# Gating a selective scan on GpSimd instead of VectorE, by way of a ScalarE copy

## The chip, the cores and the metric

The kernel runs on one core of one Trainium2 chip (trn2). The metric is the device time in microseconds (us) of one launch of the whole layer. All arithmetic named here is in float32.

## The reference, cut to what matters

One Mamba layer over 2 images of 4096 tokens, followed by a mixture of experts. With the batch and the tokens as rows:

```python
xn = layer_norm(x)                       # 512 channels
xin, z = split(xn @ in_proj_w.T, 2)      # 1024 channels each
u = silu(causal_conv4(xin) + conv_b)
dt, B, C = split(u @ x_proj_w.T, [32, 48])        # B, C: 16 states
delta = softplus(dt @ dt_proj_w.T + dt_proj_b)
# for every channel d and state n, along the tokens t:
h[t] = exp(delta[t] * A[d, n]) * h[t-1] + delta[t] * u[t] * B[t, n]
y[t] = sum_n(h[t] * C[t, n]) + u[t] * D_skip[d]
x = x + (y * silu(z)) @ out_proj_w.T     # y * silu(z): "the gate product"
tn = layer_norm(x)
logits = tn @ gate_w.T + gate_b          # 8 experts: "the logits' bias"
# then top 2 of 8 experts with a capacity, each expert a 512-2048-512 gelu MLP
```

## The kernel before, in words

The program has four stages with a barrier of all engines between them. Stage A makes u, silu(z) and B, C, dt and puts them in HBM. Stage B, which the change touches, runs the scan, the gate product, the output projection, the second layer norm and the logits. Stage C routes the tokens, stage D runs the experts. Each engine has its own instruction list, written out by hand, and waits on named semaphores; nothing plans the order at run time.

Stage B works in **groups**. A group is 256 tokens of one image (`TC = 256`); there are 16 steps q times 2 images b, so 32 groups, g = 2q + b. A group has 8 **units** c of 128 channels, and each unit has two halves h of 8 states. A half is a **slot**, s = 2c + h, so a group has 16 slots. Groups 0, 1 and 30, 31 are written out; the 28 between them are a loop over q.

What each engine does for a slot or a unit, in the order in which it stands in its list (`group_b` of each engine):

- **VectorE (DVE)**: `scan(c, h)` (L1432, one scan instruction over 8 states x 257 columns); then `inputs` of the next slot (L1417, a short one, and L1421, 128x2048); between units also `move_du` (L1406), which needs delta*u of the next unit. In odd slots it then does `gate(c-2)` (L1443), which reads y from PSUM and silu(z) from SBUF. In slots 7 and 9 it does the layer-norm statistics of the group before (L1451, L1458), in 13 and 15 `keep_logits` (L1464).
- **ScalarE (ACT)**: `keep_state` of slot s-2 (L858), which waits for that scan; `decays` of slot s (L866, 8 exponentials, which the scan of slot s needs); in even slots `copy_yT(c-2)` (L882, waits for the sums of unit c-2), in odd ones `skip(c)` (L874). Beside these, by the slot tables: `relu_abs` (L829, L833) and `exp_line` (L839, L842) at `ACT_DT`, `square` (L850, L852) at `ACT_SQUARE`, `copy_x1` (L887) at `ACT_X1`, `token_rstd` (L892, L894), `copy_tnT` (L898).
- **GpSimd (POOL)**: in even slots `input_u(c+1)` (L562, delta*u of the next unit); `times_c(s)` (L570, the states times C, which waits for `keep_state(s)`); then the steps of the softplus at `POOL_LOG` (`log_step`, L578, L585, L590), and small work for the second layer norm (`guard_variance` L600, `refine_rstd` L606 to L614, `normalise` L623 and L625).
- **TensorE (PE)**: `turn_back(c-1)` in even slots (L1115), `sums(s)` (L1098, L1103: adds the 8 states up in PSUM by 16 transposing matmuls); and at `PE_DT` the product that delta comes from (L1087), at `PE_OUT` and the slot behind each the output projection of the group before (`out_product`, two parts for each half of the tokens, L1131 and L1136), at `PE_TR` the transposes of the normalised tokens of two groups before (L1145), at `PE_LOGIT` the logits (L1152). One PSUM bank, `misc_ps`, serves all of these but the logits, so each use waits for ScalarE to have read the one before it.
- **SyncE (SP)**: issues the loads and stores. `load_unit(c)` loads u and z of unit c into rings of four, once `gate(c-4)` is done.

The scan of slot m may start once the decays of m, the inputs of m, and the sums of slot m-4 (a ring of four state buffers) are there. y goes by way of PSUM: `sums` leaves y transposed, `copy_yT` takes it to SBUF, `turn_back` turns it back into PSUM, `gate` reads it there.

Of the kernel before, what the change touches and what calls it, by code (L numbers as in the profile page):

```python
# [20 lines left out]
P = 128  # L21
# [55 lines left out]
def metaformer_layer(nc, x, x_tok, ln_w, ln_b, in_wT, conv_w, conv_b, xp_wT, dt_wT, dt_b, A_log, D_skip,  # L77
# [28 lines left out]
    with ExitStack() as ctx:  # L106
# [96 lines left out]
        du_ps = banks[:, 5 * 512 - TC:5 * 512]  # L203
        yT_ps, y_ps = bank[5], bank[6][:, 0:TC]
        lg_ps = bank[6][:, TC:TC + NE]
        misc_ps = bank[7]
# [18 lines left out]
        POOL_EPS = 9  # L225
        ACT_RS = 12
        POOL_NEWTON = 11
        POOL_NORM = (12, 13)
        ACT_TNT = (12, 13)
        DVE_LOGITS = (13, 15)  # L230

# [123 lines left out]
        def _(sp):  # L355
# [77 lines left out]

            def load_unit(q, b, c):
                n = NB * CI * q + CI * b + c
                at_least(sp, sem("B_gated"), n - RING + 1)
                r = c % RING
                for t, d in ((u_t, u_d), (z_t, z_d)):
                    sp.dma_start(t[r], d[c * P:(c + 1) * P, tok(q, b)]).then_inc(sem(f"B_uz_loaded{r}"), 16)

# [17 lines left out]
            def group_b(q, b, first, last):  # L458
                for c in range(CI):
                    load_unit(q, b, c)  # L460
                    if c == 1 and not first_pair(q):
                        store_group(q - 1, b)
                    if c == 2 and not first:
                        load_xt(*before(q, b))
                    if c == 3 and not last_pair(q):
                        load_dt(q + 1, b)
                    if c >= BC_FIRST and not last:
                        load_bc(*after(q, b), c - BC_FIRST)

            for b in range(NB):  # L470
                load_dt(0, b)
            for piece in range(BC_PIECES):
                load_bc(0, 0, piece)
# [39 lines left out]
        def _(pool):  # L513
# [40 lines left out]
            def input_u(q, b, c):  # L554

                n = NB * CI * q + CI * b + c
                r = c % RING
                if c in (0, HC):
                    pool.wait_ge(sem("B_delta_made"), 2 * (2 * q + b) + 1 + c // HC)
                pool.wait_ge(sem(f"B_uz_loaded{r}"), 32 * (q * (NB * CI // RING) + (CI * b + c) // RING + 1))  # L560
                at_least(pool, sem("B_du_moved"), n - 1)
                pool.tensor_tensor(du[c % 2], delta[b][:, c, :], u_t[r], ALU.mult).then_inc(sem("B_du"), 1)  # L562
# [10 lines left out]
            def log_step(q, b, i, k):  # L573
# [12 lines left out]
                else:  # L586
                    pool.wait_ge(sem("B_square_used"), len(LOG_SQUARES) * (g2 + 1))
                    pool.wait_ge(sem("B_relu"), 2 * (g2 + 1))
                    o = delta[b][:, i * HC:(i + 1) * HC, :].rearrange("p c t -> p (c t)")
                    pool.tensor_tensor(o, o, sp_l, ALU.add).then_inc(sem("B_delta_made"), 1)  # L590

            def mean_of(a):
# [34 lines left out]
            def group_b(q, b, first, last):  # L627
                for c in range(CI):
                    for h in range(2):
# [11 lines left out]
                        if not first:  # L641
# [4 lines left out]
                            if s in POOL_NORM:  # L646
                                normalise(*before(q, b), POOL_NORM.index(s))

            for i in range(2):
# [8 lines left out]
            for b in range(NB):  # L658
                group_b(STEPS - 1, b, False, b == 1)
            guard_variance(STEPS - 1, 1)  # L660
            refine_rstd(STEPS - 1, 1)
            for a in range(TT):
                normalise(STEPS - 1, 1, a)
            barrier(pool)

# [75 lines left out]
        def _(act):  # L741
# [135 lines left out]
            def copy_yT(q, b, c):  # L877
# [4 lines left out]
                act.activation(yT, yT_ps[:, 0:TT * P], ACT.Copy).then_inc(sem("B_yT_copied"), 1)  # L882

            def copy_x1(q, b, a):

# [10 lines left out]
            def copy_tnT(q, b, a):  # L896
                act.wait_ge(sem("B_transposed"), TT * (2 * q + b) + a + 1)
                act.activation(tnT, misc_ps, ACT.Copy).then_inc(sem("B_tnT"), 1)  # L898

            def group_b(q, b, first, last):  # L900
                for c in range(CI):
                    for h in range(2):
# [12 lines left out]
                        else:  # L915
                            skip(q, b, c)
                        if not first:
                            if s in ACT_X1:
# [29 lines left out]
            for c in (CI - 2, CI - 1):  # L948
                copy_yT(STEPS - 1, 1, c)
            for a in range(TT):  # L950
                copy_tnT(STEPS - 1, 0, a)
            for a in range(TT):
                copy_x1(STEPS - 1, 1, a)
            token_rstd(STEPS - 1, 1)
            for a in range(TT):
                copy_tnT(STEPS - 1, 1, a)
            barrier(act)

# [51 lines left out]
        def _(pe):  # L1010
# [65 lines left out]
            def dt_product(q, b, r):  # L1076

                g = 2 * q + b
                if r == 0:
                    pe.wait_ge(sem(f"B_dt_loaded{b}"), 16 * (q + 1))  # L1080
                else:
                    pe.wait_ge(sem("B_abs"), 4 * g + r)
                if r == 2:
# [72 lines left out]
            def group_b(q, b, first, last):  # L1156
                g = 2 * q + b
                for c in range(CI):
                    for h in range(2):
# [15 lines left out]
                        if not first_pair(q) and s in PE_TR:  # L1175
                            if PE_TR.index(s) == 0:
                                if last:
                                    pe.wait_ge(sem("B_x1_copied"), TT * g)
                                else:
                                    pe.wait_ge(sem("B_abs"), 4 * (g + 2))  # L1180
                            transpose_tn(q - 1, b, PE_TR.index(s))

# [11 lines left out]
            for a in range(TT):  # L1194
                transpose_tn(STEPS - 1, 0, a)
                pe.wait_ge(sem("B_logits_kept"), TT * (2 * STEPS - 2) + a)
                logit(STEPS - 1, 0, a)
# [3 lines left out]
            for a in range(TT):  # L1201
                transpose_tn(STEPS - 1, 1, a)
                pe.wait_ge(sem("B_logits_kept"), TT * (2 * STEPS - 1) + a)
                logit(STEPS - 1, 1, a)
# [96 lines left out]
        def _(dve):  # L1301
# [132 lines left out]

            def gate(q, b, c):

                n = NB * CI * q + CI * b + c
                dve.wait_ge(sem("B_y_ready"), n + 1)
                if c == 0:
                    at_least(dve, sem("B_out_done"), TT * (2 * q + b - 1))  # L1440
                if c == HC:
                    at_least(dve, sem("B_out_done"), TT * (2 * q + b))
# [16 lines left out]

            def keep_logits(q, b, a):  # L1460
                t = TT * (2 * q + b) + a
                dve.wait_ge(sem("B_logits_done"), t + 1)
                j0 = (q * TT + (b * (L // P) + a)) * NE
                dve.tensor_tensor(logits[:, bass.ds(j0, NE)], lg_ps, gate_bb, ALU.add)\  # L1464
                    .then_inc(sem("B_logits_kept"), 1)

            def group_b(q, b, first, last):
                for c in range(CI):
                    for h in range(2):
# [10 lines left out]
                        if not first_pair(q) and s in DVE_LOGITS:  # L1480
                            keep_logits(q - 1, b, DVE_LOGITS.index(s))
                        if h == 1:
                            if c >= 2:
                                gate(q, b, c - 2)
                            elif not first:
                                gate(*before(q, b), CI - 2 + c)
                        if not first and s in DVE_STATS:
# [11 lines left out]
            for b in range(NB):  # L1499
                group_b(STEPS - 1, b, False, b == 1)  # L1500
            for c in (CI - 2, CI - 1):
                gate(STEPS - 1, 1, c)
            for a in range(TT):
                keep_logits(STEPS - 1, 0, a)
            for a in range(TT):
                statistics(STEPS - 1, 1, a)
            aggregate(STEPS - 1, 1)
            for a in range(TT):
                keep_logits(STEPS - 1, 1, a)
            barrier(dve)  # L1510
# [301 lines left out]
```

## Time and profile before

| | us |
|---|---|
| median of 3 runs | 6914.42 (6912.19 to 6920.11) |
| the profiled execution | 6913.23 |
| its span, first to last instruction | 6911.5 |
| busy in the span: PE, DVE, ACT, POOL | 5140.1, 5023.2, 3634.7, 3594.1 |
| mean granted TensorE clock | 0.847 of full speed |

The span divides by what the engines do: stage A to about 1.0 ms, stage B from there to about 4.83 ms, then C and D. In the page's 40 slices VectorE is at 9 tenths or more from the eighth to the 27th, in stage B, and GpSimd at 8 tenths; TensorE is at 9 tenths or more in stage D. So the numbers of the whole span say little on stage B, and the rows further down are of that stage alone.

### The profile page before, as it was taken

How to read it: one execution, taken by the hardware profiler on the slowest of the kernel's cores; microseconds unless marked ns; L12 is line 12 of the kernel's file. 1: busy time of each engine (PE TensorE's matmuls, PEld its weight loads, DVE VectorE, ACT ScalarE, POOL GpSimd, SP SyncE). 2: the span in 40 equal slices, each digit the busy share in tenths (PEclk: the TensorE clock that was granted, in tenths of full speed). 3: DMA queues.
4: the chain of work that ended last, by engine and by line, in shares of the span. 5: the costliest groups of instructions: out<-in, count | busy, mean ns of one | idle time of the engine just before them, and what ended most of it. 6: DMA issues, size and time to landing. Idle time of an engine off the chain costs nothing.

```text
span 6911.5 us, 81954 instructions
## 1 busy us (share of the span) xinstructions
PE 5140.1 (74%) x27178; PEld 4223.1 (61%) x27178; DVE 5023.2 (73%) x4107; ACT 3634.7 (53%) x7638; POOL 3594.1 (52%) x1671
## 2 busy tenths in 40 slices
PE   6999974666666656576656566665189999999999
PEld 5666653455545554555445445554078898889888
DVE  5666648999999999999999999997843223322332
ACT  3333336767676767777777777773013333333332
POOL 1111117888888888888888888885201111111111
PEclk9999986777787778777877777777599999999999
DMA  2222232222222222222222222221102112211220
GB/s 88 94 93 87 93 111 51 67 68 67 69 69 68 70 63 71 63 73 64 73 64 70 60 75 63 75 63 43 43 19 70 46 48 75 73 45 48 75 70 7
DMA packets 385307, 454.72 MB, mean 66 GB/s; under 512 B 30387, under 2 KB 312115, under 8 KB 384530
## 3 DMA queue, kind: packets, MB, share of 16 engines
q1 hardware_dynamic: 364946, 414.84, 21.0%
q0 software_dynamic: 20096, 36.68, 2.8%
q8 instruction: 126, 2.06, 0.1%
q14 instruction: 139, 1.14, 0.1%
HBM read 332.12 MB, written 122.88 MB: 66 GB/s over the span
## 4 chain that ended last, share of the span: by engine, by line
PE 28%; issue 19%; DVE 18%; POOL 17%; DMA 1%; POOLq 0%; DVEq 0%; SPq 0%; ACT 0%; ACTq 0%
POOL buffer L570 9%; DVE banks L1421 8%; DVE buffer L1432 6%; PE banks L1276 4%; PE banks L1258 4%; PE banks L1277 4%; PE banks L1278 4%; PE banks L1260 4%; PE banks L1259 4%; POOL buffer L585 3%; POOL buffer L562 2%; DMA buffer<-z_d 1%; POOL buffer L578 1%; POOL buffer L590 1%; POOL buffer L623 1%
## 5 line engine op out<-in xcount | busy, mean ns | idle before, releaser
L570 POOL TENSOR_TENSOR buffer<-buffer 128x2048 f32<-128x2048 f32 x512 | 2135.8, 4173 | 427.3 <-ACT buffer L858 407.5
L1432 DVE TENSOR_TENSOR_SCAN buffer<-buffer,banks 128x2056 f32<-128x2056 f32 x512 | 2268.6, 4431 | 30.1 <-DVE banks L1421 6.2
L866 ACT ACTIVATE buffer<-buffer 128x256 f32<-128x256 f32 x4096 | 1685.2, 495 | 3.2 <-issue 2.6
L1103 PE MATMUL banks<-buffer 128*128 128x128 f32 x8192 | 1372.6, 340 | 101.6 <-POOL buffer L570 101.0
L1103 PEld LDWEIGHTS banks<-buffer 128*128 128x128 f32 x8192 | 1296.4, 182 | 176.4 <-POOL buffer L570 121.0
L1421 DVE TENSOR_TENSOR banks<-banks,buffer 128x2048 f32<-128x2048 f32 x512 | 1174.8, 2295 | 0.3 <-issue 0.2
L1115 PE MATMUL banks<-buffer 128*128 128x128 f32 x512 | 161.3, 414 | 1196.3 <-DVE buffer L1443 1191.8
L715 POOL DMA_INDIRECT out_dram<-buffer x80 | 130.4, 1630 | 1584.0 <-DVE buffer L1737 1213.1
L980 ACT ACTIVATE buffer<-banks,buffer 128x256 f32<-128x256 f32 (+1 forms) x640 | 296.2, 465 | 1198.5 <-PE banks L1260 1198.4
L1115 PEld LDWEIGHTS banks<-buffer 128*128 128x128 f32 x512 | 69.0, 189 | 1314.2 <-DVE buffer L1443 1250.8
L1258 PE MATMUL banks<-buffer 128*128 128x256 f32 (+1 forms) x2560 | 713.9, 279 | 3.9 <-issue 2.4
L1260 PE MATMUL banks<-buffer 128*128 128x256 f32 (+1 forms) x2560 | 713.3, 279 | 0.0
L1259 PE MATMUL banks<-buffer 128*128 128x256 f32 (+1 forms) x2560 | 712.6, 278 | 0.0
L1713 DVE TENSOR_TENSOR buffer<-buffer 128x512 fp32r<-128x512 f32 (+1 forms) x320 | 215.2, 673 | 654.9 <-ACT buffer L984 654.9
L1276 PE MATMUL banks<-buffer 128*128 128x512 f32 (+1 forms) x1280 | 508.4, 397 | 0.0
L1278 PE MATMUL banks<-buffer 128*128 128x512 f32 (+1 forms) x1280 | 505.1, 395 | 0.0
L1277 PE MATMUL banks<-buffer 128*128 128x512 f32 (+1 forms) x1280 | 505.0, 395 | 0.0
L1733 DVE TENSOR_TENSOR buffer<-banks,buffer 128x512 f32<-128x512 f32 x80 | 55.2, 690 | 610.9 <-PE banks L1278 610.9
L1258 PEld LDWEIGHTS banks<-buffer 128*128 128x128 f32 x2560 | 483.7, 189 | 6.5 <-issue 2.6
L1259 PEld LDWEIGHTS banks<-buffer 128*128 128x128 f32 x2560 | 483.7, 189 | 1.7
L1260 PEld LDWEIGHTS banks<-buffer 128*128 128x128 f32 x2560 | 484.4, 189 | 0.0
L531 POOL TENSOR_TENSOR buffer<-buffer 128x1024 f32<-128x1024 f32 x32 | 76.9, 2402 | 767.3 <-PE banks L1037 329.4
(199 smaller groups left out, 9123.5 us busy)
## 6 DMA issues: line engine op xcount, KB each, us to landing
buffer<-xdbl_d SPq DMA_DIRECT2D x256, 384.0 KB, 7.0
buffer<-in_w SPq DMA_DIRECT2D x64, 1024.0 KB, 7.6
z_d<-buffer SPq DMA_DIRECT2D x32, 1024.0 KB, 6.2
u_d<-buffer SPq DMA_DIRECT2D x32, 1024.0 KB, 6.0
buffer<-xdbl_d SPq DMA_DIRECT2D x128, 256.0 KB, 4.6
buffer<-u_d SPq DMA_DIRECT2D x256, 128.0 KB, 2.1
buffer<-z_d SPq DMA_DIRECT2D x256, 128.0 KB, 2.1
buffer<-in_x SPq DMA_DIRECT2D x32, 512.0 KB, 4.6
```

The lines of the kernel that those rows point to most:

```text
L570: pool.tensor_tensor(hv, hv, Crep[b][:, h * HN:(h + 1) * HN, :], ALU.mult)\
L866: ins = act.activation(seg(dA[h])[:, n, 1:SEG], delta[b][:, c, :], ACT.Exp, scale=A_neg[:, c * NS + h * HN + n:c * NS + h * HN + n + 1])
L980: act.activation(h_lo[:, h, 0:n], up_ps[h % 3][:, 0:n], ACT.Gelu, bias=b1_s[:, h:h + 1]).then_inc(sem("D_gelu"), 1)
L1103: ins = pe.matmul(yT_ps[:, a * P:(a + 1) * P], seg(hb[(2 * c + h) % 4])[:, k, 1 + a * P:1 + (a + 1) * P], ident, start=False, stop=(h == 1 ...
L1258: pe.matmul(o, hi, x_hi_r[xb][:, kk, 0:n], start=(kk == 0), stop=False)
L1259: pe.matmul(o, hi, x_lo_r[xb][:, kk, 0:n], start=False, stop=False)
L1260: ins = pe.matmul(o, lo, x_hi_r[xb][:, kk, 0:n], start=False, stop=(kk == KD - 1))
L1276: pe.matmul(ps, hi, w2_hi_r[:, h, :], start=(h == 0), stop=False)
L1277: pe.matmul(ps, hi, w2_lo_r[:, h, :], start=False, stop=False)
L1278: ins = pe.matmul(ps, lo, w2_hi_r[:, h, :], start=False, stop=(h == HM - 1))
L1421: dve.tensor_tensor(dbu[:, :, 1:SEG], du_ps.rearrange("p (o t) -> p o t", o=1).broadcast_to([P, HN, TC]), Brep[b][:, h * HN:(h + 1) * HN, ...
L1432: dve.tensor_tensor_scan(hb[(2 * c + h) % 4], dA[h], banks[:, 0:HN * SEG], 0.0, ALU.mult, ALU.add)\
```

## The change

Nine things change, all in stage B.

1. `gate` moves from VectorE to GpSimd. GpSimd reads y from a new SBUF buffer `y_sb` (two of them), into which ScalarE copies it from PSUM (`copy_y`). On GpSimd it stands in even slots behind `times_c` and the small work of the slot; `copy_y(c-2)` stands in ScalarE's odd slots behind `skip(c)`.
2. `keep_logits` moves to GpSimd too. The 8 columns of logits lie beside y in the same PSUM bank, and for units 1 and 2 `copy_y` takes 264 columns instead of 256.
3. `turn_back` on TensorE waits for ScalarE's copy of y instead of VectorE's gate.
4. u and z have a semaphore each. z of unit c is loaded once `gate(c-4)` is done, u of unit c+1 once the first sums of unit c-3 are done; both are issued by SyncE in one list.
5. The output projection goes from TensorE's slots 2 to 5 to 4 to 7, the products for delta from 0, 1, 6, 7 to 0, 1, 8, 9, the transposes of the tokens from 8, 10 to 2, 3 and the logits from 10, 12 to 4, 6.
6. ScalarE's `relu_abs` goes from slots 3, 4, 10, 11 to 3, 4, 11, 12, its squares from 5, 7, 9, 11, 13, 15 to 5, 7, 9, 12, 14, 15, `copy_x1` from 7, 9 to 8, 10, `copy_tnT` from 12, 13 to 5, 7.
7. The softplus steps on GpSimd go from 3, 4, 6, 8, 8, 10, 10, 12, 14, 14 to 3, 4, 6, 8, 8, 11, 11, 13, 15, 15, and the small work one slot later.
8. The statistics on VectorE go from the odd slots 7, 9 to the even slots 8, 10.
9. The first part of an output projection waits for both `copy_tnT` of the group before it, and the second transpose's copy for the first logits.

```diff
+        y_sb = [arena.take(TC + NE) for _ in range(2)]
...
-        PE_DT = (0, 1, 6, 7)
-        PE_OUT = (2, 4)
-        PE_TR = (8, 10)
-        PE_LOGIT = (10, 12)
-        ACT_DT = (3, 4, 10, 11)
-        ACT_SQUARE = (5, 7, 9, 11, 13, 15)
-        POOL_LOG = (3, 4, 6, 8, 8, 10, 10, 12, 14, 14)
+        PE_DT = (0, 1, 8, 9)
+        PE_TR = (2, 3)
+        PE_LOGIT = (4, 6)
+        LOGIT_C = (1, 2)
+        PE_OUT = (4, 6)
+        ACT_DT = (3, 4, 11, 12)
+        ACT_SQUARE = (5, 7, 9, 12, 14, 15)
+        POOL_LOG = (3, 4, 6, 8, 8, 11, 11, 13, 15, 15)
...
-        ACT_X1 = (7, 9)
-        DVE_STATS = (7, 9)
+        ACT_X1 = (8, 10)
+        DVE_STATS = (8, 10)
...
-        POOL_NORM = (12, 13)
-        ACT_TNT = (12, 13)
-        DVE_LOGITS = (13, 15)
+        POOL_NORM = (13, 14)
+        ACT_TNT = (5, 7)
...
+            def gate(q, b, c):                       # on GpSimd
+                n = NB * CI * q + CI * b + c
+                r = c % RING
+                pool.wait_ge(sem("B_y_moved"), n + 1)
+                pool.wait_ge(sem(f"B_z_loaded{r}"), 16 * (q * (NB * CI // RING) + (CI * b + c) // RING + 1))
...
+                pool.tensor_tensor(yg[b][c], y_sb[c % 2][:, 0:TC], z_t[r], ALU.mult).then_inc(sem("B_gated"), 1)
...
+            def copy_y(q, b, c):                     # on ScalarE
+                n = NB * CI * q + CI * b + c
+                act.wait_ge(sem("B_y_ready"), n + 1)
+                at_least(act, sem("B_gated"), n - 1)
...
+                act.activation(y_sb[c % 2][:, 0:cols], y_lg_ps[:, 0:cols], ACT.Copy).then_inc(sem("B_y_moved"), 1)
...
             def turn_back(q, b, c):
-                at_least(pe, sem("B_gated"), n)
+                at_least(pe, sem("B_y_moved"), n)
...
                     if a == 0:
                         pe.wait_ge(sem("B_gated"), CI * (g + 1))
-                        if not isinstance(g, int) or g < 2 * STEPS - 2:
+                        if isinstance(g, int) and g == 0:
                             pe.wait_ge(sem("B_abs"), 4 * (g + 2) + 2)
+                        else:
+                            pe.wait_ge(sem("B_tnT"), TT * g)
...
-                dve.tensor_tensor(yg[b][c], y_ps, z_t[c % RING], ALU.mult).then_inc(sem("B_gated"), 1)
```

At the end of stage B, where no loop covers it, the last two gates go the same way, and the last four logits are copied by ScalarE (`copy_lg`) before GpSimd adds the bias.

## Rows read from the trace of the kernel before

**Rows 1.** Busy time by window: the loop of stage B (us, busy and count per engine, TensorE's clock, DMA).
```profile
1282.00:4557.00 3275.00, 2072.83 (x10204) 1675.89 (x10203) 3223.23 (x1967) 2344.67 (x5336) 2817.64 (x1236) 0.76 0.26 68
```
**Rows 2.** Waits in the same window: who waited for whom, total us, times, longest.
```profile
PE banks L1115 <- DVE buffer L1443: 1029.9, 215, 9.6
...
POOL buffer L570 <- ACT buffer L858: 352.4, 194, 4.3
...
POOL buffer L562 <- DMA buffer<-z_d: 77.5, 68, 2.7
```
**Rows 3.** Groups of VectorE's instructions in stage B: count, busy us, mean ns, idle before.
```profile
L1443 DVE TENSOR_TENSOR buffer<-banks,buffer 128x256 f32<-128x256 f32 x249 | 102.7, 413 | 6.7 <-PE banks L1115 6.7
```
**Rows 4.** VectorE in order of time: start us, duration us; the last row opens group 30.
```profile
3040.24 4.42 DVE L1432 TENSOR_TENSOR_SCAN buffer<-buffer,banks 128x2056 f32<-128x2056 f32 x1
...
3054.58 4.43 DVE L1432 TENSOR_TENSOR_SCAN buffer<-buffer,banks 128x2056 f32<-128x2056 f32 x1
...
3059.22 2.29 DVE L1421 TENSOR_TENSOR banks<-banks,buffer 128x2048 f32<-128x2048 f32 x1
3061.59 4.44 DVE L1432 TENSOR_TENSOR_SCAN buffer<-buffer,banks 128x2056 f32<-128x2056 f32 x1
3065.95 0.41 DVE L1406 TENSOR_TENSOR banks<-banks,buffer 128x256 f32<-128x256 f32 x1
...
3066.39 2.30 DVE L1421 TENSOR_TENSOR banks<-banks,buffer 128x2048 f32<-128x2048 f32 x1
3068.60 0.41 DVE L1443 TENSOR_TENSOR buffer<-banks,buffer 128x256 f32<-128x256 f32 x1
3068.93 4.42 DVE L1432 TENSOR_TENSOR_SCAN buffer<-buffer,banks 128x2056 f32<-128x2056 f32 x1
...
4556.45 4.42 DVE L1432 TENSOR_TENSOR_SCAN buffer<-buffer,banks 128x2056 f32<-128x2056 f32 x1
```
**Rows 5.** Groups of GpSimd's instructions in stage B, columns as in rows 3.
```profile
L562 POOL TENSOR_TENSOR buffer<-buffer 128x256 f32<-128x256 f32 x245 | 179.0, 731 | 90.0 <-DMA buffer<-z_d 88.3 <-issue 1.4
...
L623 POOL TENSOR_TENSOR buffer<-buffer 128x512 f32<-128x512 f32 x64 | 66.6, 1041 | 0.1
...
L606 POOL TENSOR_TENSOR buffer<-buffer 128x2 f32<-128x2 f32 x32 | 6.4, 199 | 0.5 <-ACT buffer L894 0.5
```
**Rows 6.** GpSimd in order of time, in brackets the idle time before and who ended it.
```profile
3047.89 0.73 POOL L562 TENSOR_TENSOR buffer<-buffer 128x256 f32<-128x256 f32 x1
...
3107.09 2.34 POOL L585 TENSOR_TENSOR buffer<-buffer 128x1024 f32<-128x1024 f32 x1
...
3111.90 4.18 POOL L570 TENSOR_TENSOR buffer<-buffer 128x2048 f32<-128x2048 f32 x1
```
**Rows 7.** ScalarE in order of time, slots 4 and 5 of a group.
```profile
3065.30 0.58 ACT L829 ACTIVATE buffer<-banks 128x512 f32<-128x512 f32 x1
...
3068.54 0.20 ACT L858 ACTIVATE buffer<-buffer 128x8 f32<-128x8 f32 x1
...
3072.24 1.13 ACT L850 ACTIVATE buffer<-buffer 128x1024 f32<-128x1024 f32 x1
...
3074.47 0.20 ACT L858 ACTIVATE buffer<-buffer 128x8 f32<-128x8 f32 x1
```
**Rows 8.** TensorE in order of time: slots 2, 3 and 7 of a group, and stage B's end.
```profile
3069.97 3.62 PE L1103 MATMUL banks<-buffer 128*128 128x128 f32 x16
3073.39 3.77 PE L1131 MATMUL banks<-buffer 128*128 128x512 f32 x8
...
3078.74 3.60 PE L1131 MATMUL banks<-buffer 128*128 128x512 f32 x8
3082.18 1.02 PE L1136 MATMUL banks<-buffer 128*128 128x512 f32 x2
...
3107.36 1.63 PE L1087 MATMUL banks<-buffer 33*128 33x256 f32 x4 [2.67 <-ACT buffer L833]
...
4801.14 8.66 PE L1131 MATMUL banks<-buffer 128*128 128x512 f32 x16
```

More of the change, by code:

```diff
@@ L204, in metaformer_layer @@
         yT_ps, y_ps = bank[5], bank[6][:, 0:TC]
+        y_lg_ps = bank[6][:, 0:TC + NE]
         lg_ps = bank[6][:, TC:TC + NE]
@@ L459, in group_b @@
                 for c in range(CI):
-                    load_unit(q, b, c)
+                    load_z(q, b, c)
+                    if c < CI - 1:
+                        load_u(q, b, c + 1)
+                    elif not last:
+                        load_u(*after(q, b), 0)
                     if c == 1 and not first_pair(q):
@@ L471, in _ @@
                 load_dt(0, b)
+            load_u(0, 0, 0)
             for piece in range(BC_PIECES):
@@ L590, in log_step, with keep_logits @@
                     pool.tensor_tensor(o, o, sp_l, ALU.add).then_inc(sem("B_delta_made"), 1)
+            def gate(q, b, c):
+                n = NB * CI * q + CI * b + c
+                r = c % RING
+                pool.wait_ge(sem("B_y_moved"), n + 1)
+                pool.wait_ge(sem(f"B_z_loaded{r}"), 16 * (q * (NB * CI // RING) + (CI * b + c) // RING + 1))
+                if c == 0:
+                    at_least(pool, sem("B_out_done"), TT * (2 * q + b - 1))
+                if c == HC:
+                    at_least(pool, sem("B_out_done"), TT * (2 * q + b))
+                pool.tensor_tensor(yg[b][c], y_sb[c % 2][:, 0:TC], z_t[r], ALU.mult).then_inc(sem("B_gated"), 1)
+            def keep_logits(q, b, a, source):
+                j0 = (q * TT + (b * (L // P) + a)) * NE
+                pool.tensor_tensor(logits[:, bass.ds(j0, NE)], source[:, TC:TC + NE], gate_bb, ALU.add)\
+                    .then_inc(sem("B_logits_kept"), 1)
             def mean_of(a):
@@ L647, in group_b @@
                                 normalise(*before(q, b), POOL_NORM.index(s))
+                        if h == 0:
+                            if c >= 2:
+                                gate(q, b, c - 2)
+                                if c - 2 in LOGIT_C and not first_pair(q):
+                                    keep_logits(q - 1, b, LOGIT_C.index(c - 2), y_sb[c % 2])
+                            elif not first:
+                                gate(*before(q, b), CI - 2 + c)
             for i in range(2):
@@ L659, in _ @@
                 group_b(STEPS - 1, b, False, b == 1)
+            gate(STEPS - 1, 1, CI - 2)
+            gate(STEPS - 1, 1, CI - 1)
+            for a in range(TT):
+                pool.wait_ge(sem("B_lg_moved"), a + 1)
+                keep_logits(STEPS - 1, 0, a, y_sb[0])
             guard_variance(STEPS - 1, 1)
@@ L663, in _ @@
                 normalise(STEPS - 1, 1, a)
+            for a in range(TT):
+                pool.wait_ge(sem("B_lg_moved"), TT + a + 1)
+                keep_logits(STEPS - 1, 1, a, y_sb[0])
             barrier(pool)
@@ L882, in copy_yT, with copy_lg @@
                 act.activation(yT, yT_ps[:, 0:TT * P], ACT.Copy).then_inc(sem("B_yT_copied"), 1)
+            def copy_y(q, b, c):
+                n = NB * CI * q + CI * b + c
+                act.wait_ge(sem("B_y_ready"), n + 1)
+                at_least(act, sem("B_gated"), n - 1)
+                cols = TC
+                if c in LOGIT_C and not first_pair(q):
+                    act.wait_ge(sem("B_logits_done"), TT * (2 * (q - 1) + b) + LOGIT_C.index(c) + 1)
+                    cols += NE
+                if c - 2 in LOGIT_C and not first_pair(q):
+                    act.wait_ge(sem("B_logits_kept"), TT * (2 * (q - 1) + b) + LOGIT_C.index(c - 2) + 1)
+                act.activation(y_sb[c % 2][:, 0:cols], y_lg_ps[:, 0:cols], ACT.Copy).then_inc(sem("B_y_moved"), 1)
+            def copy_lg(k):
+                act.wait_ge(sem("B_logits_done"), TT * (2 * STEPS - 2) + k + 1)
+                act.wait_ge(sem("B_logits_kept"), TT * (2 * STEPS - 2) + k)
+                if k == 0:
+                    act.wait_ge(sem("B_gated"), CI * NB * STEPS)
+                act.activation(y_sb[0][:, TC:TC + NE], lg_ps, ACT.Copy).then_inc(sem("B_lg_moved"), 1)
             def copy_x1(q, b, a):
@@ L916, in group_b @@
                             skip(q, b, c)
+                            if c >= 2:
+                                copy_y(q, b, c - 2)
+                            elif not first:
+                                copy_y(*before(q, b), CI - 2 + c)
                         if not first:
@@ L949, in _ @@
                 copy_yT(STEPS - 1, 1, c)
+                copy_y(STEPS - 1, 1, c)
             for a in range(TT):
                 copy_tnT(STEPS - 1, 0, a)
+                copy_lg(a)
             for a in range(TT):
@@ L956, in _ @@
                 copy_tnT(STEPS - 1, 1, a)
+                copy_lg(TT + a)
             barrier(act)
@@ L1176, in group_b @@
                             if PE_TR.index(s) == 0:
[L1177 to L1180, printed above, removed]
+                                pe.wait_ge(sem("B_abs"), 4 * (g + 1) + (0 if last else 2))
                             transpose_tn(q - 1, b, PE_TR.index(s))
@@ L1479, in group_b @@
                             inputs(*after(q, b), 0, 0)
[L1480 to L1486, printed above, removed]
                         if not first and s in DVE_STATS:
@@ L1500, in _ @@
                 group_b(STEPS - 1, b, False, b == 1)
[L1501 to L1504, printed above, removed]
             for a in range(TT):
@@ L1507, in _ @@
             aggregate(STEPS - 1, 1)
-            for a in range(TT):
-                keep_logits(STEPS - 1, 1, a)
             barrier(dve)
```

40 lines of the change are left out of this document (15 added, 25 removed).

## The prediction, made before the changed kernel was run

> **What bounds the kernel now.** The first view to read is the 40 slices of the page: the change touches stage B alone, and there VectorE stands at 9 tenths or more throughout. The second is the busy time of the loop of stage B by window [rows 1]: of 3275 us VectorE is busy 3223 (98%), GpSimd 2818 (86%), ScalarE 2345 (72%), TensorE 2073 (63%). GpSimd looks as if it had 14% to spare. The third view is the list of waits of that window [rows 2]: TensorE waits 1030 us for VectorE's gate, GpSimd 352 us for ScalarE's `keep_state`, 78 us for the load of u. No wait of VectorE is in it to speak of. So VectorE's own list sets the time of a group: from the scan that opens a group at 3040.24 to the one that opens the group 13 later at 4556.45 is 1516.2 us, 116.6 a group [rows 4]. What the change is worth is read from VectorE's order of time, and whether it can be had from that of GpSimd.
>
> **What VectorE saves.** The gate lasts 0.413 us [rows 3], 256 times, but not all of it is on the path. In an even slot, which has no gate, the scan follows 2.37 us after the start of the inputs (3059.22 to 3061.59); in an odd one, with a gate between, 2.54 (3066.39 to 3068.93) [rows 4]. The inputs free the engine after 2.21 (3068.60), so a scan without a gate waits 0.16 for its own inputs, and the gate fills that. It costs 0.17, not 0.41. Eight gates give 1.4 us a group. In slots 7 and 9 the statistics stand behind the gate; moved to even slots they fill that wait themselves, so there the full 0.33 between gate and scan goes: 2 x 0.16 = 0.3 more. The two logit additions give some 0.1 together (an estimate: they too stand ahead of the gate, and are thirty times smaller). A group of VectorE alone thus takes 116.6 - 1.8 = 114.8 us.
>
> **What GpSimd and ScalarE gain.** GpSimd has now 8 gates of the shape of `input_u`, 0.73 each with 0.69 from one to the next [rows 5], 5.5 us a group, and 0.3 of logits. ScalarE has 8 copies of 256 columns, 0.3 to 0.4 each (an estimate: L829 copies twice as many in 0.58 [rows 7]), 3 us a group. Summed up this fits: GpSimd goes from about 100 to 106 of 114.8 us. But GpSimd is not free when it likes: it waits for `keep_state`, and this stands in ScalarE's list behind work that waits for TensorE, which waits for GpSimd. So I follow one group by its slots, in us from its first scan. Scans start 7.0 (even to odd) and 7.2 (odd to even) apart, and 0.4 and 0.9 more behind slots 8 and 10 with the statistics, so scans 5, 7, 9, 11, 15 start at 35.4, 49.6, 64.2, 79.3, 107.7, and each ends 4.5 later.
>
> Slot 7. ScalarE begins it as scan 5 ends, 39.9. `keep_state`, decays and `skip` take 3.7 (3068.54 to 3072.24), the new copy 0.3, the square 2.2 (3072.24 to 3074.47) [rows 7], `copy_tnT` 0.5: 46.6. Only then may the first part of the output projection start, by the change's new wait. TensorE has stood idle for some 3 us before it. Such a part takes 3.6 when TensorE was busy before (with the sums behind it 5.35, 3073.39 to 3078.74), but at the end of stage B, after idle time, 16 of the same products took 8.66 where twice 3.6 would be 7.2 [rows 8]: I take 3.6 + 1.5 = 5.1, to 51.8. The sums of slot 5 stand behind (5.35 - 3.6 = 1.75), then the second part, 4.46 (3078.74 to 3083.20): 58.0. `copy_x1` in ScalarE's slot 8 waits for this, so slot 9 and with it `keep_state` of 7 begin at 58.5, though scan 7 ended at 54.1. In the kernel before, `copy_x1` stands four slots behind the projection's part, now three.
>
> GpSimd therefore has `times_c` of 7 from 58.8 to 62.9. ScalarE's slot 9 ends at 58.5 + 3.7 + 0.3 + 2.2 = 64.7, `times_c` of 8 runs from 65.0 to 69.1, then come two log steps, 4.8 (3107.09 to 3111.90 [rows 6]), the gate 0.7, and `times_c` of 9 to 78.8. TensorE idles again, so the sums of 9 take 3.4 (3069.97 to 3073.39) and the product for delta behind them 1.6 [rows 8]: 83.9. ScalarE's slot 12 waits for it, and has then `relu_abs` and `exp_line`, 3.24 (3065.30 to 3068.54), and, new in this slot, a square of 2.2: 89.3. Scan 11 ended at 83.8. `times_c` of 11 starts at 89.6, 5.5 late.
>
> From there GpSimd has no gap: 5 `times_c` at 4.12, 2 double log steps at 4.8, one at 2.3, 2 `normalise` at 2.1, 3 `input_u` and 2 gates at 0.69, and 1.3 for the five small ones (0.2 and a wait each) [rows 5, 6] make 41.5, and it delivers delta*u of unit 1 of the next group at 131.1. VectorE asks for it 4.4 (3061.59 to 3065.95 [rows 4]) after scan 1 of that group began, 114.8 + 7.0 + 4.4 = 126.2. In the kernel before it was there 3.0 early: ready at 3047.89 + 0.7 = 3048.6, wanted at 3040.24 + 11.4 = 3051.6 [rows 4, 6]. The gates and the later log steps take these 3 us and 4.9 more, which VectorE stands still, part of it already ahead of `input_u` of 7 and of 0. The next group begins as late for all engines, so this repeats.
>
> A group then takes 114.8 + 4.9 = 119.7, 3.1 more than before. It holds for groups 2 to 29 of the loop and for 30, 29 in all: +90 us. Groups 0, 1 and 31 lack part of the work and keep their gain, -3 together. Behind the last scan nothing covers the copy (0.3) and the slower gate (0.73 against 0.41, twice), and the logits take a copy each: +1.5. The sum is +88 on the profiled execution's 6913, 7001; the median of the runs shown is 1 us above that execution, so 7002.
>
> **Costed at nothing.** The copy of y ends in ScalarE's slot 2c+1, a slot before GpSimd's gate asks; TensorE's `turn_back` is released some 3 us earlier than by VectorE's gate, which is good for the sums of slot 0, and no more, since it still waits for `copy_yT`. Loads: SyncE issues as many as before. u of a unit is issued behind the z of the unit before, which waits for the gate four back on GpSimd; that is three slots, 21 us, ahead of its use, so GpSimd's 78 us of waiting for u go. This gives nothing, as `keep_state` comes later than u in those slots. If that cover were gone it would cost at most what it did, 78 us over 28 groups, of which VectorE felt none.
>
> A rule of the Trainium skill speaks against the change: GPSIMD Engine Reference, "When to use GPSIMD", puts elementwise work on VectorE, as GpSimd is about 2x slower with two inputs. The trace has 0.73 against 0.41, 1.8x; by a factor of two the two gates in the chain of 41.5 would cost 0.2 more, 6 us over the run. By the rule alone each move loses 0.3 to 0.4 of engine time to save 0.17 on the path.
>
> **Rivals.** (a) The cover holds and VectorE stays the bound. Then 31 groups save up to 1.8 and the end costs 1.5: -54, 6860. For it: GpSimd's 86%, and a margin of 3 us now. Against: even if nothing waits for TensorE, ScalarE's slot 12 takes 3.6 + 1.0 + 2.2 + 2.2 = 9.0 from 75.9, to 84.9, past the end of scan 11, and with `times_c` of 11 at 85.2 the sum of 41.5 still comes to 126.7, half a us late. This ends on the other side; it decides if `times_c` of 11 starts before 86.5, where the stall is 1.8 and eats the gain exactly. (b) In between: TensorE is at its high clock in the first part (3.6 and not 5.1) and elsewhere waits overlap better, so the stall is 1.3 to 2.3: within 14 us of before. At 3.6 alone the stall is 3.4 and the time 6958. (c) The low clock lasts longer (the window's mean is 0.76 [rows 1]): the first part takes twice 3.6 at half the clock, 2.1 more, a stall of 7, +150, 7063 and above.
>
> **How the numbers follow.** The stall of GpSimd's chain as worked out has 0.58, with 6945 to 7055 as its own range (stalls of 3 to 6.7). (a) has 0.19, (b) 0.09, (c) 0.08, and 0.06 is for a time between (b) and the forecast. The range 6880 to 7060 leaves out the best part of (a), about 0.12, and most of (c). A measurement of this kernel can tell 0.2% (14 us) from no change. Faster by more than that: 0.21; within: 0.08; slower: 0.71.
>
> **What would show it.** Right: in stage B VectorE waits at L1406 (`move_du`) for GpSimd's `input_u`, in three places a group, some 5 us in all; its share of the loop falls to about 96%; GpSimd waits 4 to 5 us for `keep_state` in slots 7 and 11; groups are 119 to 120 apart; the even and odd scans follow their inputs by the same 2.37. Wrong: no idle time of VectorE in the loop and groups 114.8 apart (the stall is not there), or a stall with another releaser than GpSimd's `input_u` (decays of ScalarE, or the sums of slot m-4).

## The result and the profile after

The changed kernel takes 7061.0 us (median of 4 runs, 7058.2 to 7064.2), the kernel before 6917.3 beside it; the ratio is 1.0207, 95% interval 1.019 to 1.0225. It is slower by 144 us, where the forecast of 7002 means 85 to 88: slower was right, the size was not, and the time lies 1 us beyond the upper end of the range.

The busy time of the changed kernel by window, its loop of stage B, answers to [rows 1] (columns: us, then PE, PEld, DVE, ACT, POOL busy, clock, DMA):

```profile
1282.00:4697.00 3415.00, 2192.71 (x10210) 1712.51 (x10210) 3170.60 (x1685) 2403.32 (x5567) 2977.77 (x1519) 0.72 0.26 65
```

VectorE was busy 98% of the loop and is now 93%; GpSimd went from 86% to 87% only: it has more to do, in a longer time. No engine is at its limit. The waits of the same window answer to [rows 2]:

```profile
PE banks L1176 <- POOL buffer L582: 859.0, 200, 7.7
POOL buffer L582 <- ACT buffer L902: 410.5, 156, 5.9
...
ACT buffer L873 <- PE banks L1160: 235.1, 57, 7.3
ACT buffer L894 <- POOL buffer L597: 220.9, 57, 6.9
ACT buffer L952 <- PE banks L1211: 169.6, 56, 3.9
DVE banks L1478 <- POOL buffer L574: 139.5, 84, 2.2
...
DVE buffer L1504 <- ACT buffer L910: 40.2, 35, 1.9
```

The new row is VectorE's: `move_du` (L1478) waits 139.5 us for GpSimd's `input_u` (L574), 84 times in 28 groups, three a group; and the scan (L1504) waits 40.2 us for ScalarE's decays (L910). The others close a ring: TensorE's sums (L1176) wait for GpSimd's `times_c` (L582), GpSimd for ScalarE's `keep_state` (L902), ScalarE for TensorE's products (L1160, L1211), and, for its square (L894), for GpSimd's log step. The wait for the load of u is gone from the list.

VectorE in order of time, where group 17 begins and ends (the first row opens group 2, the last group 31), beside [rows 4] (a row with a bracket is one that VectorE stood idle before, for so long and for whom):

```profile
1287.69 4.44 DVE L1504 TENSOR_TENSOR_SCAN buffer<-buffer,banks 128x2056 f32<-128x2056 f32 x1
...
3108.26 0.43 DVE L1478 TENSOR_TENSOR banks<-banks,buffer 128x256 f32<-128x256 f32 x1 [0.97 <-POOL buffer L574]
...
3111.13 4.44 DVE L1504 TENSOR_TENSOR_SCAN buffer<-buffer,banks 128x2056 f32<-128x2056 f32 x1
...
3124.82 0.43 DVE L1478 TENSOR_TENSOR banks<-banks,buffer 128x256 f32<-128x256 f32 x1 [2.22 <-POOL buffer L574]
...
3207.50 4.44 DVE L1504 TENSOR_TENSOR_SCAN buffer<-buffer,banks 128x2056 f32<-128x2056 f32 x1 [0.47 <-ACT buffer L910]
3214.07 0.43 DVE L1478 TENSOR_TENSOR banks<-banks,buffer 128x256 f32<-128x256 f32 x1 [2.13 <-POOL buffer L574]
...
3233.78 4.44 DVE L1504 TENSOR_TENSOR_SCAN buffer<-buffer,banks 128x2056 f32<-128x2056 f32 x1 [1.66 <-ACT buffer L910]
...
4814.21 4.44 DVE L1504 TENSOR_TENSOR_SCAN buffer<-buffer,banks 128x2056 f32<-128x2056 f32 x1 [0.20 <-ACT buffer L910]
```

The stalls for `input_u` stand in slots 15, 1 and 13, where the prediction put them, and over groups 2 to 30 they come to 5.0 us a group, the 4.9 that it forecast. But 1.4 us a group of idle time stand elsewhere, ahead of the scans of slot 13 and, in the even groups 4 to 28, of slot 0, where VectorE waits for ScalarE's decays: that releaser the prediction had named as a sign of being wrong. All idle time together is 6.6 us a group.

The 29 groups from 1287.69 to 4814.21 take 121.60 us each. In the kernel before they take 116.66, from the rows that open its groups 2 and 31:

```profile
1290.29 4.43 DVE L1432 TENSOR_TENSOR_SCAN buffer<-buffer,banks 128x2056 f32<-128x2056 f32 x1
...
4673.49 4.42 DVE L1432 TENSOR_TENSOR_SCAN buffer<-buffer,banks 128x2056 f32<-128x2056 f32 x1
```

So 29 * 4.94 = 143 of the 144 us are here.

### The profile page after: what moved, and what is told of

Same layout as the page of the kernel before. It is cut to its first block, busy times and chain, and to the rows that moved or that the text cites. A ratio compares the mean times of both kernels' runs of the same rounds, so it can differ in the third digit from the quotient of the medians.

```text
span 7057.3 us, 82941 instructions
## 1 busy us (share of the span) xinstructions
PE 5280.4 (75%) x27178; PEld 4269.2 (60%) x27178; DVE 4961.8 (70%) x3787; ACT 3699.7 (52%) x7898; POOL 3774.4 (53%) x1991
## 4 chain that ended last, share of the span: by engine, by line
POOL 32%; PE 27%; issue 20%; DVE 5%; POOLq 1%; ACT 0%; DVEq 0%; DMA 0%; ACTq 0%
POOL buffer L582 20%; POOL buffer L597 5%; PE banks L1348 4%; PE banks L1330 4%; PE banks L1332 4%; PE banks L1349 4%; PE banks L1350 4%; PE banks L1331 4%; POOL buffer L614 2%; POOL buffer L590 2%; POOL buffer L574 2%; DVE buffer L1504 1%; DVE banks L1493 1%; POOL buffer L652 1%; PE banks L1313 0%
## 5 line engine op out<-in xcount | busy, mean ns | idle before, releaser
L582 POOL TENSOR_TENSOR buffer<-buffer 128x2048 f32<-128x2048 f32 x512 | 2134.6, 4169 | 488.6 <-ACT buffer L902 475.4
L1504 DVE TENSOR_TENSOR_SCAN buffer<-buffer,banks 128x2056 f32<-128x2056 f32 x512 | 2271.1, 4436 | 88.5 <-ACT buffer L910 40.4
L1176 PE MATMUL banks<-buffer 128*128 128x128 f32 x8192 | 1515.8, 363 | 987.7 <-POOL buffer L582 984.8
L1176 PEld LDWEIGHTS banks<-buffer 128*128 128x128 f32 x8192 | 1383.5, 193 | 1121.8 <-POOL buffer L582 1075.4
L910 ACT ACTIVATE buffer<-buffer 128x256 f32<-128x256 f32 x4096 | 1684.5, 496 | 0.0
L1206 PE MATMUL banks<-buffer 128*128 128x512 f32 x1024 | 524.3, 661 | 93.3 <-ACT buffer L965 92.6
L1109 PE MATMUL banks<-buffer 128*128 128x512 f32 x1024 | 425.5, 415 | 61.2 <-ACT buffer L806 36.8
```

The lines of the kernel that those rows point to most:

```text
L582: pool.tensor_tensor(hv, hv, Crep[b][:, h * HN:(h + 1) * HN, :], ALU.mult)\
L910: ins = act.activation(seg(dA[h])[:, n, 1:SEG], delta[b][:, c, :], ACT.Exp, scale=A_neg[:, c * NS + h * HN + n:c * NS + h * HN + n + 1])
L1176: ins = pe.matmul(yT_ps[:, a * P:(a + 1) * P], seg(hb[(2 * c + h) % 4])[:, k, 1 + a * P:1 + (a + 1) * P], ident, start=False, stop=(h == 1 ...
L1206: ins = pe.matmul(misc_ps, yg[b][c][:, a * P:(a + 1) * P], out_w[:, c, :], start=(c == 0), stop=False)
L1504: dve.tensor_tensor_scan(hb[(2 * c + h) % 4], dA[h], banks[:, 0:HN * SEG], 0.0, ALU.mult, ALU.add)\
```

## The experiments

Theory S: ScalarE's slots 8 and 12 wait for TensorE's products because of the new slots, so GpSimd's chain from `times_c` of slot 11 starts late and ends with `input_u` of unit 1 after VectorE wants it. Rival L: GpSimd has not the time for the gates, whatever the slots. "A group" below is the mean over groups 2 to 30, taken as above.

**The gate's move alone.** All slot tables and the waits for `misc_ps` as before; gate, logits, the copy of y and the separate loads as changed. In the diffs of this part a minus line is the changed kernel and a plus line the run, if nothing else is said.

```diff
-        PE_DT = (0, 1, 8, 9)
-        PE_TR = (2, 3)
-        PE_LOGIT = (4, 6)
-        LOGIT_C = (1, 2)
-        PE_OUT = (4, 6)
+        PE_DT = (0, 1, 6, 7)
+        PE_OUT = (2, 4)
+        PE_TR = (8, 10)
+        PE_LOGIT = (10, 12)
+        LOGIT_C = (4, 5)
...
-        ACT_X1 = (8, 10)
+        ACT_X1 = (7, 9)
```

> The changed kernel with all slot tables and the waits for misc_ps as in the kernel before; only gate and logits are on GpSimd, the copy of y on ScalarE, u and z apart. Theory S (the slots make ScalarE's slots 8 and 12 wait for TensorE, and that is what delays GpSimd's chain): before, delta*u of unit 1 came 3.0 us early; two gates (1.4 us) and the logits (0.2) stand in the chain now, so 1.4 us of margin is left, VectorE does not wait, groups take 114.8 us, and the time is 6917 - 29*1.8 = about 6865. Rival L (the load of the gates on GpSimd is what it cannot take, whatever the slots): VectorE waits for input_u as in the changed kernel, groups of 118 or more, 6960 or above.

Measured: 6867.7 us, ratio 0.9929 (0.9914 to 0.9944), 47 us faster than the kernel before and 3 us from theory S. VectorE in order of time, groups 2 and 31 opening and one unit without a gate:

```profile
1291.68 4.44 DVE L1503 TENSOR_TENSOR_SCAN buffer<-buffer,banks 128x2056 f32<-128x2056 f32 x1
...
3023.99 4.44 DVE L1503 TENSOR_TENSOR_SCAN buffer<-buffer,banks 128x2056 f32<-128x2056 f32 x1
3028.35 0.41 DVE L1477 TENSOR_TENSOR banks<-banks,buffer 128x256 f32<-128x256 f32 x1
3028.66 0.17 DVE L1488 TENSOR_TENSOR banks<-banks,buffer 128x8 f32<-128x8 f32 x1
3028.79 2.30 DVE L1492 TENSOR_TENSOR banks<-banks,buffer 128x2048 f32<-128x2048 f32 x1
3031.18 4.44 DVE L1503 TENSOR_TENSOR_SCAN buffer<-buffer,banks 128x2056 f32<-128x2056 f32 x1
...
4627.89 4.44 DVE L1503 TENSOR_TENSOR_SCAN buffer<-buffer,banks 128x2056 f32<-128x2056 f32 x1 [0.20 <-DVE banks L1492]
```

A group takes 115.04 us, and `move_du` waits for nothing. From the odd slot's inputs to its scan it is 2.39 us (3028.79 to 3031.18), where it is 2.54 with the gate [rows 4]. The scan-to-scan time of that slot is 7.19 instead of 7.34. So the gates on GpSimd cost the kernel nothing that shows, and rival L falls, though GpSimd is busier than in the changed kernel, 2967.64 of 3220.30 us or 92% (columns as above):

```profile
1291.70:4512.00 3220.30, 2153.21 (x10192) 1655.34 (x10191) 3152.35 (x1680) 2405.59 (x5545) 2967.64 (x1512) 0.75 0.26 69
```

115.04 is what VectorE takes alone; the changed kernel's stall is 121.60 - 115.04 = 6.6 us a group.

**The slots alone.** The changed kernel's slots, waits and loads, with gate and logits on VectorE:

```diff
-                pool.tensor_tensor(yg[b][c], y_sb[c % 2][:, 0:TC], z_t[r], ALU.mult).then_inc(sem("B_gated"), 1)
+                dve.tensor_tensor(yg[b][c], y_ps, z_t[c % RING], ALU.mult).then_inc(sem("B_gated"), 1)
```

> The other half: the changed kernel's slots, waits and loads, with gate and logits back on VectorE (logits in its slots 7 and 9) and no copy of y. Theory S: copy_x1 still holds ScalarE's slot 9 back, slot 12 still holds three jobs, times_c of 11 starts near 88.6 us of the group and the chain behind it is 41.5 - 1.4 = 40.1 us, to 128.7; VectorE (116.3 a group) wants it at 127.7: a stall of 1.0 and more with the loop's edge, groups of 117.3 to 118, 6935 to 6960. Rival L: without the gates' load no stall, 116.3 a group, 6907 to 6917.

Measured: 6999.6 us, ratio 1.012 (1.0105 to 1.0136). The slots cost 85 us without any gate on GpSimd: theory S and not L, but 40 us above the upper end of what I expected. TensorE's and ScalarE's rows of group 19, whose first scan is at 3325.72, show a part of the reason:

```profile
3370.41 0.69 PE L1127 MATMUL banks<-buffer 128*128 128x128 f32 x2 [7.18 <-DVE buffer L1455]
```
```profile
3386.63 0.60 ACT L898 ACTIVATE buffer<-banks 128x512 f32<-128x512 f32 x1 [3.91 <-PE banks L1150]
```

`turn_back` of slot 4 waits again for VectorE's gate (L1455), and the logits, the sums and the projection stand behind it, so `copy_x1` (L898) comes 60.9 us into the group (59.2 to 61.0 over the groups of the loop), about as late as in the changed kernel (58.6 to 61.9), where the wait for `copy_tnT` holds it. I had taken the 58.0 of the prediction for this kernel too. Another part stands behind the jump of the loop, where VectorE waits 21.5 us in all for ScalarE's decays. How the 40 us divide was not measured, and as this kernel is held by a wait that the changed one has not, its 85 us are not a share of the 144. On these slots moving the gate costs another 61 us, on the old ones it saves 47.

**The gate made twice.** Is it the load or the chain?

```diff
+                at_least(pool, sem("B_gated"), n)
+                pool.tensor_tensor(spare, y_sb[c % 2][:, 0:TC], z_t[r], ALU.mult)
                 pool.tensor_tensor(yg[b][c], y_sb[c % 2][:, 0:TC], z_t[r], ALU.mult).then_inc(sem("B_gated"), 1)
```

> The changed kernel with every gate product made twice on GpSimd, first into a spare buffer: 0.69 us more per unit, nothing else. Theory C (what counts is the chain from times_c of 11 to input_u of unit 1, plus the path to times_c of 9 that feeds it): of the eight gates only those of slots 12 and 14 stand in the chain and that of slot 8 in the path, 3 * 0.69 = 2.1 us a group, +60: 7120. Rival L (GpSimd's load sets the group): all eight count, 5.5 us a group, +160: 7220.

Measured: 7132.3 us, ratio 1.0312 (1.0295 to 1.033), 71 us above the changed kernel. Eight gates would be 160, three 60: about three and a half count, a little more than expected. GpSimd is on the path in part of the group only.

**The two heads of the chain.** `copy_tnT` of the second half in ScalarE's slot 6, the square of slot 12 in 13 (its log step in GpSimd's slot 12), and both:

```diff
-        ACT_TNT = (5, 7)
+        ACT_TNT = (5, 6)
```
```diff
-        ACT_SQUARE = (5, 7, 9, 12, 14, 15)
-        POOL_LOG = (3, 4, 6, 8, 8, 11, 11, 13, 15, 15)
+        ACT_SQUARE = (5, 7, 9, 13, 14, 15)
+        POOL_LOG = (3, 4, 6, 8, 8, 11, 12, 13, 15, 15)
```

> The changed kernel with ScalarE's second copy_tnT in slot 6 instead of 7 (ACT_TNT = 5, 6). Theory C: the output projection's first part may then start behind the sums of slot 4, at 46.5 us of the group instead of 49.2, and at a higher clock, copy_x1 comes 3.6 us earlier, and so does times_c of 11: the stall of 6.6 us a group falls by 3.6 to 3.9, 105 to 113 us, to 6948 to 6956. Rival: the wait in slot 8 is absorbed on the way and slot 12 alone sets times_c of 11: 7050 to 7061.

> The changed kernel with the square that stands in ScalarE's slot 12 moved to 13, and the log step that uses it in GpSimd's slot 12 instead of 11. Theory C: keep_state of 11 comes 2.2 us earlier, GpSimd's work behind it is the same, so the stall falls by 2.2 us a group, 64 us: 6997. Rival: the square is late in slot 13 as well and the log step waits for it, no gain: 7050 to 7061.

> Both of the last two. Theory C: 6.1 us of the 6.6 of stall go, groups of 115.3 to 115.8 us: 6880 to 6895, with everything else of the changed kernel kept. Rival: the two do not add up, since one wait takes the other's place: 6940 or above.

Measured: 6948.9 us (1.0046, 1.003 to 1.0063), 7011.0 (1.0133, 1.0116 to 1.015) and 6896.8 (0.997, 0.9958 to 0.9983). The first gives 112 us where 105 to 113 were expected, the second 50 of 64, both together 164, where 166 to 181 were expected. Two jobs of ScalarE, one a slot earlier and one a slot later with the log step that uses it, turn a loss of 144 us into a gain of 21, with all the rest of the change in place. TensorE, in the changed kernel and then with `copy_tnT` in slot 6:

```profile
3160.31 5.37 PE L1206 MATMUL banks<-buffer 128*128 128x512 f32 x8 [2.73 <-ACT buffer L965]
```
```profile
3092.89 3.06 PE L1176 MATMUL banks<-buffer 128*128 128x128 f32 x16
3095.78 3.60 PE L1206 MATMUL banks<-buffer 128*128 128x512 f32 x8
```

The first part of the projection lasts 5.37 us behind 2.73 us of idle time and 3.60 directly behind the sums. TensorE's granted clock was 0.68 of full speed in the first stretch and 1.00 in the second. So the wait costs its own length, and here 1.8 us of the products behind it.

**The loop's jump.** The changed kernel's stall in slot 0, 1.7 us for the decays, comes in the even groups 4 to 28, behind each of the 13 jumps back of the loop, which holds two groups. Three runs with longer rounds; `k` is 2 steps (6 jumps back) on the changed kernel, 7 steps (one) on it and on the run with both jobs moved:

```diff
-            with act.Fori(1, STEPS - 1) as q:
-                for b in range(NB):
-                    group_b(q, b, False, False)
+            with act.Fori(0, (STEPS - 2) // k) as j:
+                for r in range(1, k + 1):
+                    for b in range(NB):
+                        group_b(k * j + r, b, False, False)
```

> The changed kernel with the loop of stage B holding two steps (four groups) per round on all engines, so 7 loop edges instead of 14; nothing else differs. Theory E (at the edge ScalarE loses some 1.5 us of issue in a slot that is on the path, seen as 1.7 us of VectorE's wait for decays in slot 0 of every even group): half of these go, 7 * 1.7 = 12 us, 7049. Rival: the 1.7 us belongs to even groups by the schedule, not by the loop's jump: 7061, with the wait in every even group still.

> The changed kernel with seven steps per round of the loop, so that two rounds are left and 1 jump stands between them instead of 13 (plus the way in). Theory E2 (a jump costs ScalarE 1.4 us of issue in a slot that is on the path; with two groups between jumps half of it is paid back by another wait, with more groups between them the rest of the stall is that of groups without a jump, 121.1): 29 * (121.6 - 121.1) = 14 us, 7047. Rival: the waits in slot 0 cost nothing at all, as the run with 7 edges was only 3 us faster: 7058 to 7061.

> The run with copy_tnT in slot 6 and the square in slot 13, with seven steps per round. There 14 of 28 groups, those behind a jump, still showed a stall of 1.9 us in slot 1 and the others none. Theory E2: the stall is the jump's, 12 of 14 go, 12 * 1.9 = 23 us: 6874. Rival: it belongs to even groups by the schedule: 6897 as before.

Measured: 7057.8 (1.0207, 1.0193 to 1.022), 7052.1 (1.0193, 1.0179 to 1.0207) and 6883.4 (0.9953, 0.9939 to 0.9966). ScalarE in the second of them, as it passes from group 14 to 15, where there is no jump, and from 15 to 16, where there is one:

```profile
2867.66 1.15 ACT L898 ACTIVATE buffer<-buffer 128x1024 f32<-128x1024 f32 x1
2868.71 0.20 ACT L904 ACTIVATE buffer<-buffer 128x8 f32<-128x8 f32 x1
...
2988.94 1.15 ACT L898 ACTIVATE buffer<-buffer 128x1024 f32<-128x1024 f32 x1
2991.59 0.21 ACT L904 ACTIVATE buffer<-buffer 128x8 f32<-128x8 f32 x1 [1.51 <-issue]
```

The idle time is the jump's: 1.5 us in which ScalarE has nothing to wait for. VectorE's stall in slot 0 goes with it: 13 of them in the changed kernel, 6 with rounds of two steps, one with rounds of seven, so it does not belong to even groups by their schedule. But taking 7 of 13 jumps away gave 3 us and not the 12 I expected, and that is no gain that shows: the kernel before ran 3 us faster beside this run too, and the ratios are the same. In the trace VectorE's stalls for the decays of slot 0 fall by 12 us and those for `input_u` grow by 10: the next stall takes the place. With all but one jump gone it is 9 us (6 if each is set against the kernel before beside it), against 14 expected, a group taking 121.24 instead of 121.60. Where the other two stalls are gone too, the same step gives 13 us (10 against the kernel before); the 23 expected for it were too many, as smaller waits came up in groups that had had none. Gains of this size are near what such comparisons resolve; the times of the groups in the traces, 0.36 us shorter in the one pair and 116.07 against 115.75 in the other, agree with them.

## Why the prediction was right and wrong, step by step

**VectorE saves 0.17 us a gate, 1.8 a group.** Right in kind and 0.2 too high: 0.15 a gate (2.54 to 2.39), and 116.66 - 115.04 = 1.6 a group. A test of its own, on the kernel before (the minus lines here): VectorE's gate cut in two halves, one behind the inputs of each slot, and the logits' bias in slots 12 and 14.

```diff
-                        if h == 1:
-                            if c >= 2:
-                                gate(q, b, c - 2)
+                        if c >= 2:
+                            gate(q, b, c - 2, h)
```

> The kernel before with VectorE's gate cut in two halves of 128 columns, one behind the inputs of each slot (the logits' bias in slots 12 and 14). Theory B (a scan waits 0.16 us for its own inputs, and what stands between fills that): a half takes some 0.19 us from start to start, 0.03 more than the wait it fills, so a unit pays 0.06 instead of 0.17 and the kernel gains 256 * 0.11 = 28 us, 6889. Rival: the wait is not there in the way the rows read, and two halves cost more fixed time than one whole: 6917 or up to 6940.

Measured: 6884.7 us, ratio 0.9959 (0.9946 to 0.9973), 30 us faster, with as much arithmetic and 256 more instructions. The scan-to-scan time of an even slot grows by 0.02 us, that of an odd one falls by 0.15. An even slot's inputs, half gate and scan:

```profile
3070.00 2.29 DVE L1421 TENSOR_TENSOR banks<-banks,buffer 128x2048 f32<-128x2048 f32 x1
3072.20 0.28 DVE L1445 TENSOR_TENSOR buffer<-banks,buffer 128x128 f32<-128x128 f32 x1
3072.39 4.43 DVE L1432 TENSOR_TENSOR_SCAN buffer<-buffer,banks 128x2056 f32<-128x2056 f32 x1
```

**The path to `times_c` of 11.** The steps of the prediction against group 17, in us from its first scan (3111.13), and against the mean of groups 3 to 29. The prediction's numbers have 2.2 added, the stall of slot 1, which lies ahead of all of them. ScalarE and GpSimd in group 17:

```profile
3171.76 0.60 ACT L952 ACTIVATE buffer<-banks 128x512 f32<-128x512 f32 x1 [3.91 <-PE banks L1211]
...
3198.50 0.60 ACT L873 ACTIVATE buffer<-banks 128x512 f32<-128x512 f32 x1 [1.62 <-PE banks L1160]
...
3203.98 0.20 ACT L902 ACTIVATE buffer<-buffer 128x8 f32<-128x8 f32 x1
...
3230.23 0.21 ACT L902 ACTIVATE buffer<-buffer 128x8 f32<-128x8 f32 x1 [1.44 <-issue]
```
```profile
3188.55 4.18 POOL L582 TENSOR_TENSOR buffer<-buffer 128x2048 f32<-128x2048 f32 x1
...
3204.26 4.16 POOL L582 TENSOR_TENSOR buffer<-buffer 128x2048 f32<-128x2048 f32 x1 [5.89 <-ACT buffer L902]
...
3230.52 4.17 POOL L582 TENSOR_TENSOR buffer<-buffer 128x2048 f32<-128x2048 f32 x1 [1.30 <-ACT buffer L902]
...
3246.41 0.72 POOL L574 TENSOR_TENSOR buffer<-buffer 128x256 f32<-128x256 f32 x1
```

| step | predicted + 2.2 | group 17 | mean of 3 to 29 |
|---|---|---|---|
| first part of the projection starts | 48.8 | 49.2 | 49.0 |
| `copy_x1` | 60.2 | 60.6 | 60.7 |
| `times_c` of 9 starts | 76.9 | 77.4 | 77.5 |
| product for delta read by ScalarE | 86.1 | 87.4 | 87.1 |
| `keep_state` of 11 | 91.5 | 92.9 | 92.6 |
| `times_c` of 11 starts | 91.8 | 93.1 | 92.9 |
| `input_u` of unit 1 of the next group is ready | 133.3 | 136.0 | 135.1 |

The order was right in each of these. **Two terms of the path were mis-sized.** The first part of the projection was taken at 5.1 us and takes 5.6 in the mean (3.7 to 6.7 in the groups whose eight products are all recorded): half a us by `copy_x1`. And the sums and the product behind `times_c` of 9 were taken at 3.4 + 1.6 = 5.0 us. In group 17 they take 5.7, TensorE having idled 5.32 us before them:

```profile
3192.79 3.68 PE L1176 MATMUL banks<-buffer 128*128 128x128 f32 x16 [5.32 <-POOL buffer L582]
3196.39 2.07 PE L1160 MATMUL banks<-buffer 33*128 33x256 f32 x4
```

The granted clock of this stretch was 0.50. The row that the product's 1.6 was read from [rows 8] had 0.65, while that of the sums had 0.50 already, so most of the 0.7 us is the product, 2.07 instead of 1.63. In the mean of the groups this term is 0.4 us too small. In sum `times_c` of 11 starts 1.1 us later than forecast, 1.3 in group 17.

**"From there GpSimd has no gap."** This step failed. The work of the chain was sized well: in group 17 from 93.1 to 136.0 is 42.9 us, of which 1.30 is idle, so 41.6 of work, where 41.5 was summed up. But at the jump of the loop, every second group, ScalarE's `keep_state` of 14 is late by its 1.44 us of issue, and `times_c` of 14 waits for it: 0.7 us in the mean of the groups. I had no term for it. In the kernel before the jump does not show, as ScalarE waits there for the scan of slot 14 anyway:

```profile
3147.18 0.22 ACT L858 ACTIVATE buffer<-buffer 128x8 f32<-128x8 f32 x1 [1.68 <-DVE buffer L1432]
```

**The sum.** The forecast's group of 119.7 us, 1.1 of the path and 0.7 of the gap make 121.5, and 121.60 was measured. That the waits for `input_u` alone came to the forecast's 4.9 is in part luck: the chain was later than forecast, and VectorE paid the rest in its waits for the decays, which stand behind the same late `keep_state` on ScalarE. The run with one jump left agrees on the second only in kind: there `input_u` is ready with the gap gone, but `times_c` of 11 starts 0.3 later, so 0.4 us a group are gained and not 0.7. Why the first part of the projection and the product are slower in some groups than in others no run takes apart.

**The range.** The forecast's own range was for stalls of 3 to 6.7 us, and the stall was 6.6, inside it. With that stall the prediction's sum gives some 7051 us. What carried the time past 7060 is VectorE's own time, 115.0 us a group instead of 114.8 (7 us), and the kernel before, which was 3 us slower beside the changed one than when the forecast was made. Rival (c), a longer low clock in the first part, had a stall of 7 and 7063. That is close to the time, but only some 0.5 us a group of its cause was there, so it is not what happened.

**The signs.** VectorE does wait at `move_du` in three places, 5.0 us in all, and the scans follow their inputs by 2.39 us, as forecast. GpSimd waits 3.9 us for `keep_state` in slot 7 and 5.6 in slot 11, where 4 to 5 were named, VectorE's share is 93% and not 96, and groups are 121.6 apart and not 119 to 120.

**Costed at nothing.** The copy of y and the earlier `turn_back` did cost nothing, as the run with old slots shows; TensorE's 1030 us of waiting for the gate [rows 2] were worth nothing where they did not stand ahead of ScalarE's work. The load of u is no longer waited for, and that gave nothing by itself.

**The rule of the Trainium skill** (GPSIMD Engine Reference, "When to use GPSIMD": elementwise work with two inputs on VectorE, GpSimd about 2x slower). The gate takes 0.73 us on GpSimd and 0.41 on VectorE, 1.8x, so the trace agrees on the instruction. It does not decide the kernel: with the old slots the gate on the slower engine makes the whole 47 us faster, since VectorE is the one without idle time. The rival that GpSimd's cover holds (6860, chance 0.19) is what the gate's move does alone; the slots took it away.

## What to carry to other kernels

Before work is moved to an engine with idle time, follow one period of it slot by slot and ask which delivery the bound engine takes from it, with what margin; the busy share did not tell (GpSimd at 92% was harmless here with one table of slots, at 87%, with the same work in a longer time, it stalled VectorE with another). Change the place of the work and the order of the rest in separate versions: the move alone was the best kernel of this study, 47 us faster, and with the new order on top it was 193 us slower than that. Where a list has no margin left, count what hides in margins, such as products that take longer behind idle time, or the jump of a loop.

## What the runs showed of the hardware

- A scan of VectorE that waits for the inputs instruction right before it started 0.16 to 0.18 us after that one let an independent instruction start (2.37 to 2.39 against 2.21 us). A half gate between the two, 0.19 us to the next start, cost 0.02 us.
- At the jump of a loop ScalarE was without work for 1.4 to 1.7 us (13 jumps), and at the same place without a jump for none.
- Eight products of 128x512 took 3.60 us behind a busy TensorE, at a granted clock of 1.00, and 5.37 behind 2.73 us of idle time, at 0.68. Sums of 16 transposes took 1.97 us in the median behind a busy TensorE (240 in the changed kernel's loop, 1.91 to 3.68) and 3.67 behind 3 us or more of idle time (152, 2.76 to 3.68); the one shown with 3.68 ran at 0.50, the lower of the two levels of the clock.
